# First attention: value projections of two neighbouring pairs of heads in one matmul, and the latents' keys and queries in one

### Which function is being tuned?

```python
xn = layernorm(x, ln_x_g, ln_x_b)          # context, 512 rows
ln = layernorm(latents, ln_l_g, ln_l_b)    # 256 rows
q = (ln @ Wq)
kv = jnp.concatenate([xn @ Wkv, ln @ Wkv], axis=1)   # keys and values of 768 rows
qn = rmsnorm(q, qn_g) * scale
kn = rmsnorm(k, kn_g)
sim = jnp.einsum('bhid,bhjd->bhij', qn, kn)
attn = jax.nn.softmax(sim, axis=-1)
out = jnp.einsum('bhij,bhjd->bhid', attn, v)
return out @ Wout + bout
```

### Which lines change?

Values are projected for two neighbouring pairs at once: each tile of rows is loaded as weights and 256 columns are streamed, in three steps of two tiles that are spread over two pairs (steps 0 and 1 of the coming two pairs in the odd pair, step 2 in the even one). The two latent tiles of keys and queries are likewise one matmul each, with 256 columns taken from the key and the query weights. The buffers hold the values of two pairs each; the second one lies in the tile `w_d_late`, which is filled with weights only after the attention. Stores of values out of PSUM are three of 512 columns for two pairs, where they were two of 512 and two of 256.

```diff
@@ -111,7 +111,9 @@
         ssm = sb("ssm", [P, 2 * (KT + QT)])
         rk = sb("rk", [P, 2 * (KT + QT)])
         kn = sb("kn", [P, KT + QT, P])
-        v_cur = [sb(f"v_cur{p}", [P, KT, 2, DH]) for p in range(2)]
+
+        w_d_late = sb("w_d_late", [P, 6, HT * P])
+        v_duo = [sb("v_duo0", [P, KT, 4 * DH]), w_d_late]
         kT = [sb(f"kT{p}", [P, NKEY]) for p in range(2)]
         qT = [sb(f"qT{p}", [P, S]) for p in range(2)]
         kTb = sb("kTb", [P, NKEY], bf16)
@@ -123,7 +125,6 @@
         pT_all = sb("pT_all", [P, KT, 2, S])
         pT = [pT_all[:, c, :, :] for c in range(KT)]
         p_sum = [sb(f"p_sum{p}", [P, 2, S]) for p in range(2)]
-        w_d_late = sb("w_d_late", [P, 6, HT * P])
         rcT = sb("rcT", [P, S])
         ones_f = sb("ones_f", [P, P])
         oT = sb("oT", [P, NP, S])
@@ -193,11 +194,12 @@
         aff, aff2 = (pT[p][:, 0, :].rearrange("p (t e) -> p t e", t=XT) for p in range(2))
         top1 = sb("top1", [P, XT, 8])
         tsum = sb("tsum", [P, XT])
-        split = v_cur[0][:, :, :, :].rearrange("p t h d -> p (t h d)").bitcast(bf16)[:, 0:XT * 3 * E2] \
+        v_flat = v_duo[0][:, :, :].rearrange("p t d -> p (t d)").bitcast(bf16)
+        split = v_flat[:, 0:XT * 3 * E2] \
             .rearrange("p (t s e) -> p t s e", t=XT, s=3)
         resid = masked
         wT = pT_all[0:E2 + 1, 2:4, :, :].rearrange("p c h q -> p (c h q)")[:, 0:XT * P]
-        splitT = v_cur[1][:, :, :, :].rearrange("p t h d -> p (t h d)").bitcast(bf16)[0:96, 0:XT * P]
+        splitT = v_flat[0:96, 2 * KT * P:2 * KT * P + XT * P]
 
         lg = [spare1[:, p * CTB * S:(p + 1) * CTB * S].rearrange("p (k q) -> p k q", k=CTB) for p in range(2)]
         qpT = spare1[:, 2 * CTB * S:2 * CTB * S + XT * P]
@@ -671,7 +673,7 @@
             def turn_ff0(k):
                 pe.wait_ge(ld_ff0, 16)
                 if k == 0:
-                    pe.wait_ge(v_left, 1)
+                    pe.wait_ge(v_left, 2)
                 for i in range(CTB):
                     last = t.transpose(PS[:, V_BANK + k, i * P:(i + 1) * P], ff0[:, k, i * P:(i + 1) * P], ident[:, :])
                 last.then_inc(set_filled, 1)
@@ -692,24 +694,31 @@
                 if m > 1:
                     pe.wait_ge(kt_left, 2 * m - 1 + j)
                 cols = slice(m % HP * P, m % HP * P + P)
-                for i in range(4):
-                    tile_i = 4 * j + i
-                    a, tile_i = (2, tile_i - QT) if tile_i >= KT else (0, tile_i)
-                    last = t.matmul(PS[:, kq_bank(m, j), i * P:(i + 1) * P],
-                                    actT[:, m // HP, tile_i * P:(tile_i + 1) * P], w_qkv[:, a, cols],
+                if j == 0:
+                    for i in range(4):
+                        last = t.matmul(PS[:, kq_bank(m, j), i * P:(i + 1) * P],
+                                        actT[:, m // HP, i * P:(i + 1) * P], w_qkv[:, 0, cols],
+                                        start=True, stop=True)
+                else:
+
+                    by_tile = PS[:, kq_bank(m, j), :].rearrange("p (a t n) -> p t a n", a=2, t=QT)
+                    for i in range(QT):
+                        last = t.matmul(by_tile[:, i, :, :],
+                                        actT[:, m // HP, (CTB + i) * P:(CTB + i + 1) * P], w_qkv[:, 0:3:2, cols],
+                                        start=True, stop=True)
+                last.then_inc(kq_filled, 1)
+
+            def project_v(k, s, bank=V_BANK):
+
+                if s == 1 and k > 0:
+                    pe.wait_ge(v_left, 3 * k + 1)
+                m = 2 * k
+                cols = slice(m % HP * P, m % HP * P + 2 * P)
+                for i in range(2):
+                    tile_i = 2 * s + i
+                    last = t.matmul(PS[:, bank, 2 * i * P:2 * (i + 1) * P],
+                                    actT[:, m // HP, tile_i * P:(tile_i + 1) * P], w_qkv[:, 1, cols],
                                     start=True, stop=True)
-                last.then_inc(kq_filled, 1)
-
-            def project_v(m, name):
-                if name == "V1":
-                    pe.wait_ge(r_left, m + 1)
-                elif m > 0:
-                    pe.wait_ge(v_left, 2 * m)
-                cols = slice(m % HP * P, m % HP * P + P)
-                lo, hi = (0, 4) if name == "V0" else (4, KT)
-                for i in range(lo, hi):
-                    last = t.matmul(PS[:, V_BANK, (i - lo) * P:(i - lo + 1) * P],
-                                    actT[:, m // HP, i * P:(i + 1) * P], w_qkv[:, 1, cols], start=True, stop=True)
                 last.then_inc(v_filled, 1)
 
             def turn(m, j):
@@ -738,7 +747,7 @@
             def shift_rows(m):
 
                 pe.wait_ge(negm_done, m + 1)
-                pe.wait_ge(v_left, 2 * m + 1)
+                pe.wait_ge(v_left, 3 * (m // 2) + (3 if m % 2 else 2))
                 for h in range(2):
                     for qt in range(QT):
                         last = t.matmul(PS[h * DH:(h + 1) * DH, V_BANK, qt * P:(qt + 1) * P],
@@ -775,7 +784,7 @@
                 for c in (2 * q, 2 * q + 1):
                     pe.wait_ge(exp_done, 6 * n + c + 1)
                     for h in range(2):
-                        last = t.matmul(PS[h * DH:(h + 1) * DH, O_BANK, 0:S], v_cur[n % 2][:, c, h, :],
+                        last = t.matmul(PS[h * DH:(h + 1) * DH, O_BANK, 0:S], v_duo[n // 2 % 2][:, c, (n % 2 * 2 + h) * DH:(n % 2 * 2 + h + 1) * DH],
                                         pT[c][:, h, :], start=(c == 0), stop=(c == KT - 1),
                                         skip_group_check=True)
                     last.then_inc(pv_done, 1)
@@ -793,7 +802,8 @@
             pe.wait_ge(hidden_out, 1)
             project_kq(0, 0)
             project_kq(0, 1)
-            project_v(0, "V0")
+            project_v(0, 0)
+            project_v(0, 1, V_BANK + 1)
             project_kq(1, 0)
             turn(0, 0)
             project_kq(1, 1)
@@ -879,14 +889,20 @@
                     pe.wait_ge(set_dve, kept(f"lat{b}"))
                 if after:
                     maxima(n + 1, 0)
-                project_v(n, "V1")
+
+                pe.wait_ge(r_left, n + 1)
+                if n % 2 == 0:
+                    project_v(n // 2, 2)
+                elif after:
+                    project_v(n // 2 + 1, 0)
                 if n < NP - 2:
                     if (n + 2) % HP == 0:
                         pe.wait_ge(hidden_out, (n + 2) // HP + 1)
                     project_kq(n + 2, 0)
                 if after:
                     maxima(n + 1, 1)
-                    project_v(n + 1, "V0")
+                    if n % 2:
+                        project_v(n // 2 + 1, 1)
                 if n < NP - 2:
                     project_kq(n + 2, 1)
                 if after:
@@ -1199,15 +1215,13 @@
             keep_raw(0)
             keep_ctx(0)
 
-            def keep_v(m, name):
-
-                act.wait_ge(v_filled, 2 * m + (1 if name == "V0" else 2))
-                if m > 1 and name == "V0":
-                    act.wait_ge(pv_done, 6 * (m - 1))
-                lo, hi = (0, 4) if name == "V0" else (4, KT)
-                s_.activation(v_cur[m % 2][:, lo:hi, :, :],
-                              PS[:, V_BANK, 0:(hi - lo) * P]
-                              .rearrange("p (t h d) -> p t h d", t=hi - lo, h=2), ACT.Copy).then_inc(v_left, 1)
+            def keep_v(k, s, bank=V_BANK):
+
+                act.wait_ge(v_filled, 3 * k + s + 1)
+                if k > 1 and s == 0:
+                    act.wait_ge(pv_done, 6 * (2 * k - 2))
+                s_.activation(v_duo[k % 2][:, 2 * s:2 * s + 2, :],
+                              PS[:, bank, :].rearrange("p (t d) -> p t d", t=2), ACT.Copy).then_inc(v_left, 1)
 
             def square(m, j):
 
@@ -1261,7 +1275,8 @@
 
             square(0, 0)
             square(0, 1)
-            keep_v(0, "V0")
+            keep_v(0, 0)
+            keep_v(0, 1, V_BANK + 1)
             square(1, 0)
             square(1, 1)
             act.wait_ge(vec_ready, 3)
@@ -1297,7 +1312,10 @@
                 exps(n, 2)
                 if after:
                     keep_k1(n + 1)
-                keep_v(n, "V1")
+                if n % 2 == 0:
+                    keep_v(n // 2, 2)
+                elif after:
+                    keep_v(n // 2 + 1, 0)
                 if after:
                     keep_q(n + 1)
                 exps(n, 3)
@@ -1306,8 +1324,8 @@
                     square(n + 2, 1)
                 exps(n, 4)
                 exps(n, 5)
-                if after:
-                    keep_v(n + 1, "V0")
+                if after and n % 2:
+                    keep_v(n // 2 + 1, 1)
 
             def keep_hT(k, b, bank):
                 act.wait_ge(ln_T[k], b + 1)
```

### What does the profiler show before the change?

How to read it: one execution, slowest core, us unless ns; L and a number is a source line. 1 busy time by engine, 2 the same in 40 slices (tenths; PEclk the granted TensorE clock), 3 DMA queues, 4 the chain that set the end, 5 groups by cost and what they waited for, 6 DMA issues and landing times.

```text
span 753.7 us, 13644 instructions
## 1 busy us (share of the span) xinstructions
PE 669.5 (89%) x4911; PEld 480.8 (64%) x4911; DVE 477.4 (63%) x943; ACT 339.6 (45%) x696; POOL 408.5 (54%) x408
## 2 busy tenths in 40 slices
PE   3799999999999999999999999899980657799996
PEld 2576666676767677676776755499980444556564
DVE  3588887767888777887677975334332355344544
ACT  1465665746656556665566653233320213222221
POOL 4578878667776878877798756430007750000000
PEclk9899999999999999999999999999995688899999
DMA  8800000000000000000000003457723100011110
GB/s 260 252 28 1 1 2 2 1 1 3 1 1 1 9 5 10 5 5 1 10 5 3 6 1 112 133 154 224 191 51 78 50 21 1 1 32 32 34 29 28
DMA packets 55784, 33.61 MB, mean 45 GB/s; under 512 B 13841, under 2 KB 54280, under 8 KB 55594
## 3 DMA queue, kind: packets, MB, share of 16 engines
q1 hardware_dynamic: 51722, 28.53, 13.5%
q0 software_dynamic: 2048, 3.28, 1.6%
q10 hardware_dynamic: 1952, 0.99, 0.6%
HBM read 25.83 MB, written 7.86 MB: 45 GB/s over the span
## 4 chain that ended last, share of the span: by engine, by line
PE 70%; DVE 13%; POOL 6%; issue 5%; DMA 3%; ACT 1%; SPq 1%; ACTq 1%; POOLq 0%; DVEq 0%
PE PS L778 10%; PE PS L765 9%; PE PS L698 6%; PE PS L711 5%; PE PS L721 4%; PE PS L1100 4%; PE PS L734 4%; PE PS L1087 4%; PE PS L1090 4%; PE PS L998 3%; POOL oT L619 3%; DVE part_max L1515 3%; PE PS L759 3%; PE PS L1008 3%; PE PS L787 2%
## 5 line engine op out<-in xcount | busy, mean ns | idle before, releaser
L1515 DVE TENSOR_REDUCE part_max<-PS 128x2 f32<-128x768 f32 x128 | 122.0, 954 | 46.9 <-PE PS L734 46.2
L506 POOL TENSOR_TENSOR p_sum<-p_sum,pT_all 128x512 f32<-128x512 f32 x94 | 120.0, 1277 | 36.8 <-ACT pT_all L1257 33.4
L492 POOL TENSOR_TENSOR rk<-ssm,neg_half 128x8 f32<-128x8 f32 x64 | 112.0, 1750 | 5.3
L1257 ACT ACTIVATE pT_all<-PS,mask_bias 128x512 f32<-128x512 f32 x128 | 85.1, 690 | 55.8 <-PE PS L765 55.8
L765 PE MATMUL PS<-qT,kT 64*128 64x256 f32 x768 | 99.8, 379 | 0.0
L778 PE MATMUL PS<-pT_all,v_cur 128*64 128x256 f32 x768 | 93.5, 384 | 0.0
L765 PEld LDWEIGHTS PS<-qT,kT 64*128 64x128 f32 x768 | 74.7, 191 | 9.6
L619 POOL DMA_INDIRECT oT<-slots_out,dest_out x32 | 33.0, 1032 | 77.7 <-DMA slots_out<-actT 68.6
L698 PE MATMUL PS<-w_qkv,actT 128*128 128x128 f32 x512 | 69.3, 280 | 1.7 <-DVE actT L1471 1.7
L778 PEld LDWEIGHTS PS<-pT_all,v_cur 128*64 128x64 f32 x768 | 49.6, 137 | 24.3 <-issue 5.7
L698 PEld LDWEIGHTS PS<-w_qkv,actT 128*128 128x128 f32 x512 | 63.9, 196 | 2.0 <-issue 2.0
(11 more groups left out here) (227 smaller groups left out, 1196.4 us busy)
## 6 DMA issues: line engine op xcount, KB each, us to landing
slots_in<-zero_row SPq DMA_DIRECT2D x1, 2560.0 KB, 11.8
w_qkv<-slots_in SPq DMA_DIRECT2D x32, 80.0 KB, 2.2
slots_out<-actT SPq DMA_DIRECT2D x32, 80.0 KB, 2.0
w_g<-in_L_ffn_wg SPq DMA_DIRECT2D x16, 128.0 KB, 2.6
w_u<-in_L_ffn_wu SPq DMA_DIRECT2D x16, 128.0 KB, 2.8
oT<-in_L_ffn_wg SPq DMA_DIRECT2D x16, 128.0 KB, 2.4
oT<-in_L_ffn_wu SPq DMA_DIRECT2D x16, 128.0 KB, 2.4
ctxT<-in_L_ffn_wd SPq DMA_DIRECT2D x16, 128.0 KB, 2.9
```

Source lines behind the costliest of these rows:

```text
L492: g.tensor_tensor(rk[:, part], ssm[:, part], neg_half[:, 0:8], ALU.pow).then_inc(rk_done, 1)
L506: g.tensor_tensor(p_sum[n % 2][:, :, :], first[:, :, :], pT[c][:, :, :], ALU.add) \
L1257: s_.activation(pT[c][:, :, :], src, ACT.Exp, bias=mask_bias[:, tile_c:tile_c + 1]) \
L1515: v_.tensor_reduce(part_max[:, i // 2, i % 2, :], PS[:, bank:bank + 2, 0:NKEY // 2], AX.X, ALU.max) \
```

### How long did it take before?

| what | value |
|---|---|
| median of 3 runs | 756.82 us (755.25 to 757.03) |
| profiled execution | 755.44 us, span 753.7 us, mean granted clock 0.957 |
| TensorE matmul busy | 669.5 us, 89% of the span |
| TensorE weight load busy (overlaps) | 480.8 us, 64% |
| VectorE busy | 477.4 us, 63% |
| GpSimd busy | 408.5 us, 54% |
| ScalarE busy | 339.6 us, 45% |
| projection of keys and queries, L698 | 512 records, 69.3 us, mean 280 ns |
| projection of values, L711 | 384 records, 60.2 us, mean 293 ns |

### What happened to the run time?

New time over old: 1.0096, so slower.

The kernel takes 763.69 us in the median (762.46 to 765.32), against 756.7 us before: a ratio of 1.0096, interval 1.008 to 1.0113. It is slower by 7 us. The profiled execution has a span of 760.6 us, 6.9 us more than before; its mean granted clock is 0.952 (0.957 before).

A forecast was written before the change was run, and what follows sets the result against it. TensorE was taken to set the first attention's pace; of a possible 10 us saving, later second maxima left 0.04 us in each of 32 pairs, about 1.3 us, giving 755.5 us, between 750.5 and 760.5.

The forecast's parts named there:

- the gain kept in each pair: First attention: of TensorE's saving, 0.04 us kept in each of 32 pairs, about 1.3 us.
- the price of a wide record: Value and key projections: 0.215 us per 256-column record against 0.124 for 128; a product 0.43 us instead of 0.50.
- TensorE's saving over two pairs together: First attention: ten wide products save about 0.6 us over two pairs, sixteen times that 10 us, were TensorE alone to count.
- the 0.35 forecast: Value step ahead of the second maxima: two wide products, 0.86 us against 0.50, so these maxima come 0.35 us later.
- The step that held: Even pairs: third maxima wait for VectorE's reduction, 0.27 + 0.86 us of matmuls against at least 1.3 of reduction and start-up.
- the other outcome: First attention: GpSimd's chain takes on 0.1 us more per pair, 3.2 us in all, 760.0 us; slower given 0.24.
- GpSimd's powers: Key scaling: the second scaled half, needed by the transposes, waits for these powers; GpSimd had only 0.28 us spare between them.

### Why was the prediction wrong?

**The cause.** The forecast was 755.5 us, between 750.5 and 760.5. The change made the kernel 7 us slower (763.69 us against 756.7) because its three value steps are spread unevenly over two pairs of heads: two in the odd pair (n odd in the code), one in the even. With the same wide products spread evenly, three in each pair, the kernel took 755.91 us, and with the uneven order but narrow products of 128 columns it took 765.02. The order of the steps carries the loss, and the width carries next to none of it.

**How the uneven order costs time.** The step ahead of the second of a pair's four maxima grew from four narrow records to four wide ones, in every pair: 0.42 us more from the first to the second maxima. In the odd pair the step behind them stayed as long as it was, so the pair went from 12.68 to 13.03 us, with TensorE on the chain of waits all the way. In the even pair the step behind them is gone, 1.0 us of TensorE's work; but the third and fourth maxima can only start when VectorE has reduced the ones before, with the division of the output and a sum of squares in between, and only 0.39 us came back. The even pair stood at 12.71 us. Cutting 0.47 us off that sum of squares brought the even pair to 12.40 us and the kernel to 759.07, and left the odd pair at 13.08. Over the last 24 of the 31 steps from pair to pair the trace adds 3.95 us, 0.35 to 0.37 in each odd pair and -0.05 to 0.03 in each even one. The only waits of TensorE that it lists there are for VectorE's reductions: 15 of them, 6.0 us, for 3 of 1.1 us before, and 3 of 1.2 us with the same wide products and their stores spread evenly. In the first seven pairs VectorE also prepares the next batch. There the maxima waited for it before the change too, in even and odd pairs, so nothing makes up for the later second maxima: the waits for these reductions went from 4.5 to 8.0 us, and the seven pairs together from first to last by 2.3 us.

**Where the sum failed: the gain kept in each pair, and the price of a wide record.** The prediction added TensorE's saving over two pairs together, 10 us in all, and kept 0.04 us of it in every pair, without adding up the odd and the even pair by themselves. That step failed. The odd pair has eight wide value records where it had twelve narrow ones, and where TensorE alone sets its pace, it lost 0.35 us, and the even pair gained next to nothing. The prediction's own prices (0.215 us for a wide record, 0.124 for a narrow one) already give the odd pair, as an estimate, 0.10 us more to do: 1.72 us for 1.49 on values, 0.86 for 0.99 on the latents' keys and queries.

The saving itself was sized wrong as well. The price of 0.215 us was taken from the matmuls of the scores and gave every wide product a gain of 0.07 us. The scores run two products of 64 rows side by side; the projections fill all 128 rows, and in the trace after the four wide records of a step start at 218.36 us and the next group at 219.33, 0.2425 us each. Two narrow ones take 0.245 (eight in 0.98 us). By these times a wide product, two records, saves about 0.01 us instead of 0.07; between the kernel with narrow and the one with wide products in the same order, the odd pair's six products show 0.10 us, 0.017 each. The step ahead of the second maxima grew by 0.42 us and not by the 0.35 forecast. A narrow record already took about half the time of a wide one (0.1225 and 0.2425 us), so there was next to nothing to save.

The Trainium skill, page "TensorE: Matmul & The Clock Gate", section "Back-to-back issue gap", puts the gap of an isolated matmul at full clock at N / 2.4 + 2.5 ns. By that, an estimate, one of 256 columns takes 109.2 ns where two of 128 take 111.7, a gain of 2%; the ratio in the trace is near it, 0.2425 us against two of 0.1225 to 0.124, a gain of 1 to 2% (the records here are longer, of fp32). For a stream of weight loads and matmuls the same section has other figures, about 81 ns with 128 columns and 131 with 512, by which a wide matmul would be far cheaper for each column; the fp32 records of this trace, loads and matmuls in turn, do not show that: 0.1225 us with 128 columns and 0.2425 with 256.

**The step that held.** That the second maxima come later, and that the even pair then waits for VectorE's reductions, was foreseen, and so was a loss as the other outcome, 760.0 us. The mechanism named for that loss was another: GpSimd's powers, which the scaled keys wait for. The trace shows no wait of TensorE for the scaled keys in the last 24 pairs; the chain passes through VectorE's reductions in the even pair and stays on TensorE in the odd one. The keys and queries of the latents alone, made wide with the values as they were, took 755.94 us against 756.81, no measurable part of it either way.

**What stays open.** Of the 6.9 us between the two profiled executions, 1.3 lie behind the attention. They do not point to the change: the part behind the last matmul that spreads a pair's maxima took 306.7 us in the kernel before and 308.0 in the kernel after, but also 307.9 with the latents' keys and queries alone made wide, where everything behind the attention is as before, and 311.2 with the wide products spread evenly. What makes it vary was not tried. Why a record over all 128 rows takes 0.2425 us where two side by side over 64 rows each take 0.215 was not tried either.

### What carries over to other kernels?

Price a wider matmul by a row of the same shape of array, and look first whether the narrow ones already run at the pace of their columns: if eight records of 128 take the time of four of 256 (0.98 and 0.97 us here), the wide ones save nothing. Where two engines hand each other work in turns, the amount between two hand-overs counts and not the sum: here 0.42 us more ahead of one hand-over made the odd pair 0.35 us longer, and 1.0 us less behind it gave the even pair next to nothing. Work that is batched over two rounds is best cut so that every round keeps the same share at the same place.

### What did the runs show of the hardware?

An fp32 record with 128 columns behind a load of 128 by 128 weights took 0.1225 to 0.124 us, and one with 256 columns 0.2425: nearly proportional to the columns. The weight loads, recorded at 193 ns in the mean with 128 columns, overlapped with the matmuls: TensorE shows 0.0 us of idle time ahead of either group of value projections. At the same granted clock (1.00), in the scores, two records of 256 columns side by side, each over 64 rows, took 0.215 us together, 11% less than one over 128 rows.
